# Output projections of batches 0 and 1 evicted by ScalarE and added by GpSimd in an eight-core attention block

**Trace summary.** How to read it: one execution, slowest core, us unless ns; L and a number is a source line. 1 busy time by engine, 2 the same in 40 slices (tenths; PEclk the granted TensorE clock), 3 DMA queues, 4 the chain that set the end, 5 groups by cost and what they waited for, 6 DMA issues and landing times.

```text
span 165.2 us, 7104 instructions; the slowest of 8 cores (161.7 to 165.2 us)
## 1 busy us (share of the span) xinstructions
PE 149.7 (91%) x3106; PEld 123.5 (75%) x3106; DVE 111.5 (67%) x211; ACT 103.9 (63%) x173; POOL 90.4 (55%) x117
## 2 busy tenths in 40 slices
PE   7999799899999999599996799896799968999992
PEld 5888599888588787388784687684677747788992
DVE  1000037996577999989497499996999997274631
ACT  3111738903896874969779959996659999144000
POOL 8249101920006569898598856998028580996000
PEclk9999999968999999999999999999999995999998
DMA  3799930065653931459257383383572730445524
GB/s 103 203 306 292 350 115 4 4 168 157 92 224 84 222 84 33 102 132 227 50 143 194 97 244 87 83 216 91 117 269 56 195 143 4 128 114 198 199 92 162
DMA packets 13502, 23.90 MB, mean 145 GB/s; under 512 B 3088, under 2 KB 4336, under 8 KB 13472
## 3 DMA queue, kind: packets, MB, share of 16 engines
q1 hardware_dynamic: 11472, 20.11, 42.3%
q0 software_dynamic: 1760, 3.18, 7.4%
q10 hardware_dynamic: 240, 0.16, 0.4%
HBM read 7.72 MB, written 4.19 MB: 72 GB/s over the span
## 4 chain that ended last, share of the span: by engine, by line
PE 34%; DVE 16%; issue 12%; ACT 6%; DMA 5%; SPq 4%; POOL 4%; DVEq 0%; POOLq 0%; ACTq 0%
PE ps_p L429 19%; PE ps_a L429 7%; DMA kd<-kt 4%; PE ps_s L445 4%; DVE weights L853 3%; DVE split L765 3%; DVE mx L820 3%; DVE ex L827 3%; SPq L203 2%; ACT kt L585 2%; PE ps_a L479 2%; POOL weights L969 2%; POOL kt L1000 2%; ACT pt L650 2%; SPq L207 2%
## 5 line engine op out<-in xcount | busy, mean ns | idle before, releaser
L429 PE MATMUL ps_p<-split,wk 128*128 128x512 f32 x144 | 37.6, 414 | 0.0
L429 PE MATMUL ps_p<-split,wo 128*128 128x512 f32 (+1 forms) x168 | 36.6, 372 | 0.7 <-DVE xs L879 0.7
L429 PEld LDWEIGHTS ps_p<-split,wo 128*128 128x128 f32 x168 | 28.5, 192 | 6.9 <-DVE xs L879 1.2
L429 PEld LDWEIGHTS ps_p<-split,wk 128*128 128x128 f32 x144 | 27.5, 197 | 7.1 <-ACT ks L610 0.8
L969 POOL TENSOR_TENSOR weights<-ex,inv 128x512 f32<-128x512 f32 x16 | 17.0, 1061 | 14.8 <-issue 12.0
L650 ACT ACTIVATE pt<-weights 32x512 f32<-32x512 f32 x32 | 20.1, 629 | 1.0 <-DVE weights L853 0.6
L199 POOL DMA_DIRECT2D kt_in<-ks x16 | 8.0, 510 | 17.3 <-ACT ks L610 16.7
L546 ACT ACTIVATE split<-oc,style 128x512 fp32r<-128x512 f32 (+1 forms) x20 | 11.1, 628 | 9.6 <-DMA oc<-ot 8.2
L639 ACT ACTIVATE ex<-ex 128x512 f32<-128x512 f32 x16 | 9.9, 628 | 11.7 <-DVE ex L827 11.7
L445 PEld LDWEIGHTS ps_s<-kd,kt 64*32 64x32 f32 x1024 | 10.7, 105 | 8.6 <-DMA kd<-kt 6.3
L445 PE MATMUL ps_s<-kd,kt 64*32 64x64 f32 x1024 | 12.3, 225 | 5.1 <-DMA kd<-kt 4.2
(11 more groups left out here) (88 smaller groups left out, 249.7 us busy)
## 6 DMA issues: line engine op xcount, KB each, us to landing
kd<-kt SPq DMA_DIRECT2D x32, 128.0 KB, 3.3
out<-xs SPq DMA_DIRECT2D x16, 256.0 KB, 3.0
xs<-in_x SPq DMA_DIRECT2D x3, 1024.0 KB, 7.0
oc<-ot SPq DMA_DIRECT2D x30, 64.0 KB, 2.5
oc<-ot POOLq DMA_DIRECT2D x18, 64.0 KB, 2.9
ks<-in_k_w_t SPq DMA_DIRECT2D x4, 256.0 KB, 7.1
xs<-in_x SPq DMA_DIRECT2D x4, 256.0 KB, 7.7
oc<-in_o_w_t SPq DMA_DIRECT2D x1, 1024.0 KB, 15.0
```

The costliest lines, as they stand in the source:

```text
L429: last = nc.tensor.matmul(bank, w[:, a, i, P * c:P * c + P], moving, start=(i == 0 and a == d), stop=(i == C - 1 and a == 1))
```

**Old kernel.**

| | before |
|---|---|
| median of 3 runs | 166.52 us |
| span of the profiled execution, slowest core | 165.2 us |
| granted TensorE clock, die 0 / die 1 | 0.984 / 0.983 |
| TensorE matmul busy | 149.7 us, 91% |
| VectorE busy | 111.5 us, 67% |
| ScalarE busy | 103.9 us, 63% |
| GpSimd busy | 90.4 us, 55% |
| multiply-add `xs<-ps_p,demod_o,xs` on VectorE (L879) | 14 instructions, mean 673 ns |
| `oc<-ot` on SyncE's queue, issue to landing | median 2.5 us |

**Task.**

```python
def modulated_linear(x, s, aff_w, aff_b, w, b):
    style = s @ aff_w.T + aff_b
    w_mod = w[None, :, :] * style[:, None, :]
    demod = jax.lax.rsqrt(jnp.sum(w_mod * w_mod, axis=2) + EPS)
    w_mod = w_mod * demod[:, :, None]
    return jnp.einsum('bni,boi->bno', x, w_mod) + b
# x: (32, 512, 512) float32, s: (32, 256); H = 16 heads, D = 32
kx = modulated_linear(x, s, k_aff_w, k_aff_b, k_w, k_b).reshape(B, N, H, D)
q = k = v = kx
scores = jnp.einsum('bnhd,bnjd->bnhj', q, k) / math.sqrt(D)   # attention of the 16 heads of a token among each other
A = softmax(scores, axis=-1)
out = jnp.einsum('bnhj,bnjd->bnhd', A, v).reshape(B, N, F)
x = x + modulated_linear(out, s, o_aff_w, o_aff_b, o_w, o_b)
```

**Change tried.** In rounds 4 to 7, VectorE finished items 16 to 23 with one multiply-add from PSUM on x, to which ScalarE had added the bias before. Now ScalarE evicts the item with scale and bias into one of four SBUF buffers, and GpSimd adds this to x, two items at the end of each of rounds 5, 6 and 7, and items 22 and 23 behind its last regroupings. ScalarE's bias passes over batches 0 and 1 are gone. The stores of batches 0 and 1 wait for GpSimd's adds. The low parts of a split (`split_low`) move behind both shifts of a round. K of batch 1 is regrouped in two halves of two chunks each, the first as soon as chunks 0 and 1 are there, with twice as many transfers of half the size.

```diff
-BIASES = {3: 0, 4: 1, 6: 2}
+BIASES = {6: 2}
+LATE_ADDS = {5: [16, 17], 6: [18, 19], 7: [20, 21]}
...
+        def kt_pair_dma(eng, hh, g, pair):
+            chunks = slice(C * hh + 2 * pair, C * hh + 2 * pair + 2)
+            return eng.dma_start(kt_in[32 * g:32 * g + 32, chunks, :],
+                                 k_rows(1)[32 * hh:32 * hh + 32, g, 2 * pair:2 * pair + 2, :])
...
+        def evicted(p):
+            return (aff_o[:, 0, :], aff_o[:, 1, :], rows_o[:, :],
+                    to_group[:, :, :].rearrange("p h t -> p (h t)"))[(p - FIRST_O) % 4]
...
 # SyncE
+            def regroup_first_k(pair):
+                sp.wait_ge(s["proj_out"], 2 * pair + 2)
+                for hh, g in K_SP:
+                    kt_pair_dma(sp, hh, g, pair).then_inc(kt_landed[1], DMA)
...
             def store(b, c):
-                done = C * b + c + 1 if b < B - 1 else C * B + c + 1
-                sp.wait_ge(s["o_out"], done)
+                if b < 2:
+                    sp.wait_ge(s["o_added"], C * b + c + 1)
+                else:
+                    sp.wait_ge(s["o_out"], c + 1 if b == 2 else 2 * C + c + 1)
                 sp.dma_start(out_v[b, c], xs[:, b, c, :]).then_inc(s["stored"], DMA)
...
             load_x(3)
+            regroup_first_k(0)
             diagonal(1)
-            for part in range(2):
-                regroup_k(1, part)
+            regroup_first_k(1)
             diagonal(2)
...
 # TensorE, bank_free
+                elif o < AFTER:
+                    pe.wait_ge(s["o_evicted"], o - FIRST_O + 1)
                 else:
-                    pe.wait_ge(s["o_out"], o - FIRST_O + 1)
+                    pe.wait_ge(s["o_out"], o - AFTER + 1)
...
 # ScalarE
+            def evict_out(p):
+                _, b, c, _ = ITEMS[p]
+                act.wait_ge(s["proj_ps"], p + 1)
+                if p >= FIRST_O + 4:
+                    act.wait_ge(s["o_added"], p - FIRST_O - 3)
+                nc.scalar.activation(evicted(p), bank_of(p), ACT.Identity,
+                                     bias=consts[:, BIAS_O + c:BIAS_O + c + 1],
+                                     scale=demod_o[:, c, b:b + 1]).then_inc(s["o_evicted"], 1)
...
                     attention_out(r - 1, 1)
+                if FILLS[r][0] >= FIRST_O:
+                    evict_out(FILLS[r][0])
                 if r in BIASES:
-                    for c in range(C if r == 3 else 2):
+                    for c in range(2):
                         add_bias(BIASES[r], c)
...
                 spread(q0)
                 spread(q1)
-                if r in BIASES and r != 3:
+                if FILLS[r][1] >= FIRST_O:
+                    evict_out(FILLS[r][1])
+                if r in BIASES:
...
 # VectorE
                 maxima(q0)
                 shift(q0)
+                maxima(q1)
+                shift(q1)
                 if r - 1 in SPLITS:
-                    if FILLS[r - 1][1] >= FIRST_O:
-                        finish(FILLS[r - 1][1])
                     for i in range(C):
                         split_low(*SPLITS[r - 1], i)
-                maxima(q1)
-                shift(q1)
...
-                if r > 0 and r - 1 not in SPLITS and FILLS[r - 1][1] >= FIRST_O:
-                    finish(FILLS[r - 1][1])
...
-                if FILLS[r][0] >= FIRST_O:
-                    finish(FILLS[r][0])
...
-            for p in range(AFTER - 1, AFTER + 2):
+            for p in range(AFTER, AFTER + 2):
                 finish(p)
...
 # GpSimd
+            def add_rows(p):
+                _, b, c, _ = ITEMS[p]
+                rows = xs[:, b, c, :]
+                pool.wait_ge(s["o_evicted"], p - FIRST_O + 1)
+                nc.gpsimd.tensor_tensor(rows, rows, evicted(p), ALU.add).then_inc(s["o_added"], 1)
...
-            regroup_k(1)
+            for pair in range(2):
+                regroup_first_k(pair)
...
                 if r in (2, 4, 6):
                     regroup_out(r // 2 - 1)
-            for half in range(2):
-                regroup_last(half)
+                for p in LATE_ADDS.get(r, []):
+                    add_rows(p)
+            regroup_last(0)
+            regroup_last(1)
+            for p in (22, 23):
+                add_rows(p)
             for c in range(C):
                 add_bias(B - 1, c)
```

More of the change, by code:

```diff
@@ L154, in build @@
             max_ready shifted exp_ready sum_ready inv_ready inv_masked
-            prob_ready turned pt_act pt_dve pt_pool vs_ready av_ps ot_ready x3_biased x_biased o_out stored""".split()
+            prob_ready turned pt_act pt_dve pt_pool vs_ready av_ps ot_ready x3_biased x_biased o_evicted o_added o_out stored""".split()
         s = {name: ctx.enter_context(nc.semaphore(name)) for name in names}
@@ L199, in kt_dma, with k_landings @@
             return eng.dma_start(dst, k_rows(b)[32 * hh:32 * hh + 32, g, :, :])
+        def kt_pair_dma(eng, hh, g, pair):
+            chunks = slice(C * hh + 2 * pair, C * hh + 2 * pair + 2)
+            return eng.dma_start(kt_in[32 * g:32 * g + 32, chunks, :],
+                                 k_rows(1)[32 * hh:32 * hh + 32, g, 2 * pair:2 * pair + 2, :])
+        def k_landings(b, queue):
+            return len(queue) * DMA * (2 if b == 1 else 1)
         def kd_dma(eng, r, g):
@@ L607, in project_out @@
                 elif b == 3 and c == 0:
-                    act.wait_ge(kt_landed[1], len(K_SP) * DMA)
-                    act.wait_ge(kt_pool[1], len(K_POOL) * DMA)
+                    act.wait_ge(kt_landed[1], k_landings(1, K_SP))
+                    act.wait_ge(kt_pool[1], k_landings(1, K_POOL))
                 nc.scalar.activation(k_rows(b)[:, :, c, :], by_group(bank_of(p)), ACT.Identity,
@@ L612, in project_out @@
                                      scale=demod_ko[:, c, b:b + 1]).then_inc(s["proj_out"], 1)
+            def evict_out(p):
[6 more added lines that the diff above has]
+                                     scale=demod_o[:, c, b:b + 1]).then_inc(s["o_evicted"], 1)
             def add_bias(b, c):
                 rows = xs[:, b, c, :]
[L617 to L620, removed]
+                act.wait_ge(s["split_lo"], C * b)
                 nc.scalar.activation(rows, rows, ACT.Identity,
@@ L877, in finish @@
                 else:
-                    dve.wait_ge(s["x_biased"], C * b + c + 1)
+                    dve.wait_ge(s["x_biased"], c + 1)
                 nc.vector.scalar_tensor_tensor(out=rows, in0=bank, scalar=demod_o[:, c, b:b + 1], in1=rows,
@@ L991, in regroup_k, with regroup_first_k @@
                     kt_dma(pool, b, hh, g).then_inc(kt_pool[b], DMA)
+            def regroup_first_k(pair):
+                pool.wait_ge(s["proj_out"], 2 * pair + 2)
+                for hh, g in K_POOL:
+                    kt_pair_dma(pool, hh, g, pair).then_inc(kt_pool[1], DMA)
             def heads_together(q):
@@ L996, in heads_together @@
                 if k == 0:
-                    pool.wait_ge(kt_landed[b], len(K_SP) * DMA)
-                    pool.wait_ge(kt_pool[b], len(K_POOL) * DMA)
+                    pool.wait_ge(kt_landed[b], k_landings(b, K_SP))
+                    pool.wait_ge(kt_pool[b], k_landings(b, K_POOL))
                 pool.wait_ge(s["v_ps"], q - Q + 1)
```

**Predicted.** The prediction took TensorE, 91% busy, to bound the kernel, its end moving with item 24's start. It summed 166.5 + 3.1 (later start) + 0.5 (longer idle time) = 170.1 us, with 167.3 to 172.3 as the range.

**After the run.** Run time went up by 4.6%.

The changed kernel takes 175.19 us as the median of 5 runs (173.2 to 177.9), the kernel before 166.52 us: 1.0457 times as long, 95% interval 1.0408 to 1.0505, or 7.6 us more. The medians lie 8.7 us apart, since in some executions cores run at a lower granted clock for a part of the kernel and take longer: the medians count these executions, the ratios here leave them out, and the table by stage leaves out such cores. The change makes the kernel slower, and by more than was forecast.

The account below looks back on a forecast made before the run.

Parts of the forecast that it names:

- The loss sits in SyncE's order: SyncE: fourth store waits for item 19's add, so batch 2's ten regroupings land at about 140.5 us, not before 136.72.
- Item 24 would start 3.1 us later: TensorE behind the rounds: adds, store, regroupings, landing and split put item 24 at 141.8 us instead of 138.65 us.
- The rounds gain 1 to 3 us: Rounds, by round 6: fewer VectorE multiply-adds, later low parts and K of batch 1 landing sooner save 1 to 3 us.
- About 0.5 us more goes to the longer idle time ahead of item 24: First two items of the tail: TensorE idles longer ahead of item 24, so about half a microsecond more can go there.
- From item 24 on TensorE runs almost without a gap, so the end moves with the start of item 24: Tail from 138.65 us: TensorE, 91% busy over the kernel, runs almost gapless, so the end shifts with item 24's start.

Follow-up runs that it names:

- both moves: Changed kernel with SyncE's batch 2 regroupings ahead of batch 0's stores and GpSimd's adds of items 22, 23 ahead of its last regroupings: 173.1 us.

**Why the prediction had the direction right and the size wrong.**

The forecast was 170.1 us with 167.3 to 172.3 as the range; measured were 175.19 us. Point by point:

- **The loss sits in SyncE's order: the fourth store of batch 0 waits for GpSimd's add of item 19, and the regroupings of batch 2's attention output, without which item 24 (the first output projection behind the rounds) can't start, wait behind it.** Right, and it is the largest part of the loss. SyncE stood 14.27 us in the four stores (2.96 before). With the regroupings put ahead of the stores and nothing else, the gap from the start of the last attention to item 24 fell from 6.58 to 2.80 us (means of the cores, as all such numbers here); it was 1.68 us before the change. So the order alone gives back 3.78 of the 4.90 us lost there.
- **Item 24 would start 3.1 us later.** The mechanism was right and the term too small: it started 4.4 us later, which is 4.90 us of gap, less the 1.05 us that the rounds gained, and 0.6 us that were there at the first scores already. In the sum (forecast for one core, here against the slowest core of the changed kernel) the second add ended at 131.4 us instead of 130.6: an add took 1.27 us where 1.07 us was priced from the bias passes. The store took 0.9 us instead of 0.7, and the ten regroupings 7.60 us instead of 6.65 (6.23 to 8.06 in the eight cores). The split began 1.5 us behind the last of them, where 2.5 us was priced for the landing, and item 24 started 1.65 us behind the split, where 1.3 us was priced: 143.0 instead of 141.8 us.
- **Not counted: other new work ahead of item 24.** ScalarE evicts item 23 (0.78 us) between its spreads (which lay out the weights for the last attention) and its split, and GpSimd's adds of items 20 and 21 come close to VectorE's low parts of batch 2 (the second half of each split operand). In the changed kernel both were over while ScalarE still waited for the regroupings (it was idle for 4.80 us), so they cost nothing there. They show once the stores are moved away: the four low parts then took 3.30 us instead of 2.74 us, and 1.12 us of the gap stayed. With these two moved away as well, in one kernel, the gap was 1.68 us again; how the 1.12 us divide between them was not measured.
- **The rounds gain 1 to 3 us.** At the lower end: 1.05 us. From the first scores to those of round 2, where the halved regrouping of K acts, it is about 0.1 us (19.9 against 20.0 us, means of the cores). The gain comes between the scores of rounds 5 and 6 (10.4 us apart instead of 11.8), and a part of it is lost again behind them.
- **About 0.5 us more goes to the longer idle time ahead of item 24.** Mis-sized: items 24 and 25 took 7.99 us instead of 6.35 us, 1.6 us more. The granted clock over them was 0.64 to 0.73 in the eight cores, and 0.77 to 1.00 in the kernel before. With the stores moved alone they still took 7.96 us, and in seven of the eight cores the granted clock was 0.50, the 1.2 GHz level, right ahead of them.
- **From item 24 on TensorE runs almost without a gap, so the end moves with the start of item 24.** This step failed. It was read from the kernel before and taken over for a kernel in which GpSimd has two adds more in that very stretch. The rest behind item 25 took 19.10 us instead of 16.98 us: GpSimd ran six additions back to back while VectorE wrote the low parts of the last batch's first half, and those took 7.29 to 8.16 us for four, where they had taken 2.45 to 3.34 us. With the same six additions made to wait until the low parts were written, they took 1.66 us and the rest 17.02 us.

The terms that were missed add up: 1.3 us in the start of item 24 (4.4 against 3.1 us), 1.1 us in items 24 and 25 (1.6 against 0.5 us) and 2.1 us behind them make 4.5 us; the medians of the times are 5.1 us over the forecast.

The cause of the measured outcome, in one sentence: SyncE's stores, made to wait for GpSimd's adds, held the regroupings that item 24 needs, and lengthened the gap ahead of it by 4.9 us; behind that wait items 24 and 25 ran at a lower clock, for 1.6 us; and GpSimd's additions ran over VectorE's low parts in the tail, for 2.1 us, against a gain of 1.1 us in the rounds. Putting the regroupings first gives back 3.8 of the 4.9 us, and other new work then holds item 24 for the rest.

With all of that work kept but moved (regroupings first, item 23's eviction behind the split, the adds of items 18 to 21 a round earlier, the last six additions behind the low parts), the gap, items 24 and 25 and the rest all came back to the values of before (1.68, 6.36 and 17.00 us). The kernel was still 1.0195 times as long (1.0076 to 1.0315), since two or three of four adds then ran over the low parts of batch 1 (4.58 to 5.57 us instead of 2.73) and the rounds took 89.16 us instead of 86.61. That the change could be placed so that it gains was not shown.

What stays open is why the clock falls in one case and not in the other. A copy of 0.63 us put ahead of ScalarE's split in the kernel before lengthened the gap by 0.42 us and cost nothing that can be measured (1.004 times, 0.9969 to 1.0112), so that every gap is paid again in clock does not hold. But this does not settle what the clock did in the changed kernel, since the copy leaves the idle time ahead of the last attention as it was: 1.75 to 1.96 us in the eight cores, against 1.71 to 1.94 us without it. With the change it is 2.15 to 2.27 us, and ScalarE evicts item 22 (0.76 us) right ahead of the spreads that this attention waits for; with the stores moved it is 2.14 to 2.24 us, and all eight cores ran items 24 and 25 at a lower clock. Nor does that idle time decide it alone: with all of the work moved it was 2.15 to 2.39 us, and three of the eight cores kept 1.00.

**What to carry to other kernels.**

Before a store, or anything else in a DMA queue, is made to wait for a slower producer, read what is issued behind it by the same engine: here 3.8 us came back when ten transfers that waited for nothing slow were put ahead of the stores. When additions go to GpSimd, look at what VectorE does at that time with two operands in SBUF, and keep the two apart; work that is off the critical path in the chain of waits can still stop an instruction that is on it. And a tail that shows no gap in the kernel before has to be read again with the new work laid into it.

**What the runs showed of the hardware.**

GpSimd's additions held up VectorE's `scalar_tensor_tensor` where the two ran at the same time: four low parts of 512 columns took 2.74 us alone, 3.30 us with the end of one pair of adds over them, and 4.58 to 5.57 us with two or three adds; four of 256 columns took 1.66 us alone, 2.47 us in most cores of the kernel before (there the first bias pass began 1.06 us behind the first low part, and only the last of the four was held, for 1260 ns instead of about 480) and 7.29 to 8.16 us under six additions. The record of a held instruction shows it as busy, so a mean or a longest duration gives it away, and VectorE's own waits do not. The Trainium skill, page "SBUF — State Buffer", section "Who interferes with whom", says that a VectorE instruction with two SBUF inputs contends with a GpSimd instruction that reads SBUF, and that the ports which the two share are an exclusive lock. The traces agree that the two contend, with 473 ns grown to 6127 ns. That is more than one instruction's worth: it spans about five of GpSimd's additions of 1.05 to 1.31 us each, so here VectorE did not get its turn between two of them. Elsewhere it did: with both moves, two adds and the low parts of batch 2 ran at the same time, the adds took 1.72 us instead of 1.25 us each, and the longest low part took 1.76 us (core 5). The record of the low part that was held in the changed kernel also began 0.3 us ahead of the first addition, so the order of the records did not tell which engine was held. That the two share a port is the page's account; no run here shows a port.

The clock did not follow each gap. In the kernel before, TensorE was idle for 1.71 to 1.94 us ahead of the last attention. In three cores the clock then stayed at 1.00, and items 24 and 25 took 5.66 us; in the other five it fell during that attention or right behind it, and they took 6.47 to 7.16 us. With the copy added, two cores with 1.91 us of idle time kept 1.00, and two with 1.95 and 1.96 us did not.
